# First scatter of a hypergraph layer made transposed, its node degrees summed on VectorE

## What was changed

The scatter takes the edge features as the stationary operand and the transposed incidence as the moving one, so its result has features in rows and 512 nodes in columns, in two banks. VectorE multiplies each bank by `Dn_wide`, the degrees' inverses along the columns in every partition. The degrees are summed on VectorE from the incidence and the first row of `adj` in every partition, mostly in the body before. ScalarE issues a store of Dn (512 values) to memory and a load that spreads it over all partitions (256 KB). The incidence of samples from 2 on is made by ScalarE as Sign, then Square, in place of one VectorE operation. `turn_low` now stands ahead of `z2_low` on VectorE, and `split_turn` ahead of `split_z2` on ScalarE.

```diff
+            def load_w_wide(s):
+                wait(eng, squares_added, 3 * s)
+                eng.dma_start(w_wide, adj[s, 0:1, :].to_broadcast([P, C])).then_inc(w_wide_loaded, 16)
...
-            def scale_mix(s):
-                eng.wait_ge(Dn_ready, s + 1)
-                wait(eng, y_lo_ready, 4 * s)
-                for t in range(NT):
-                    eng.activation(mix[:, t, :], ps[:, t, 0:D], ACT.Copy, scale=Dn[:, t:t + 1]).then_inc(mix_scaled, 1)
+            def store_degrees(s):
+                eng.wait_ge(Dn_ready, s + 1)
+                eng.dma_start(Dn_rows[s].rearrange("(t p) -> p t", p=P), Dn[:, :],
+                              allow_slow_non_contiguous=True).then_inc(Dn_row_stored, 16)
+            def spread_degrees(s):
+                eng.wait_ge(Dn_row_stored, 16 * (s + 1))
+                wait(eng, square_psum, s)
+                eng.dma_start(Dn_wide, Dn_rows[s:s + 1, :].to_broadcast([P, C])).then_inc(Dn_wide_loaded, 16)
+            def sign_incidence(s):
+                eng.wait_ge(adjT_ready, 4 * (s + 1))
+                eng.wait_ge(scatter2_psum, 2 * s)
+                eng.wait_ge(scatter1_psum, 2 * s)
+                eng.activation(incT[:, :, :], adjT[:, s % 2, :, :], ACT.Sign).then_inc(incT_signed, 1)
+                eng.wait_ge(incT_signed, s - PE_TRANSPOSED + 1)
+                eng.activation(incT[:, :, :], incT[:, :, :].bitcast(f32), ACT.Square).then_inc(incT_ready, 1)
...
 # ScalarE, body
                 normalise_X(r)
                 if first_layer:
+                    store_degrees(s)
                     split_edges(s, 0)
                 split_XT(r)
                 if first_layer:
-                    scale_mix(s)
+                    spread_degrees(s)
+                    split_turn(s)
                 split_z2(r)
-                if first_layer:
-                    split_turn(s)
...
                 if prepare:
                     split_x(s + 1)
+                    sign_incidence(s + 1)
...
+            def sum_degrees(s, tiles):
+                eng.wait_ge(w_wide_loaded, 16 * (s + 1))
+                wait(eng, squares_added, 3 * s)
+                eng.wait_ge(inc_ready, s + 1)
+                for t in tiles:
+                    wait(eng, D_summed, 4 * s + t)
+                    eng.tensor_tensor_reduce(degree_terms, inc[:, t, :].bitcast(f32), w_wide, 1.0, 0.0, ALU.mult, ALU.add,
+                                             D_sum[:, t:t + 1]).then_inc(D_summed, 1)
...
+            def scale_mixT(s):
+                eng.wait_ge(Dn_wide_loaded, 16 * (s + 1))
+                wait(eng, y_lo_ready, 4 * s)
+                for d in range(DT):
+                    eng.wait_ge(scatter1_psum, 2 * s + d + 1)
+                    eng.tensor_tensor(mixT[:, d, :], ps[:, MIXT_BANKS[d], :], Dn_wide, ALU.mult).then_inc(mixT_ready, 1)
...
 # VectorE, first sample
+                sum_degrees(0, range(NT))
+                degrees(0)
                 edges(0)
                 scale_w2()
-                degrees(0)
                 centre_w2()
+                scale_mixT(0)
                 turn_low(0)
...
 # VectorE, body
                 if first_layer:
-                    degrees(s)
-                if last_hop:
-                    if first_layer:
-                        last_stats(r - 1)
+                    scale_mixT(s)
+                    turn_low(s)
                 z2_low(r)
-                if first_layer:
-                    turn_low(s)
+                if last_hop and first_layer:
+                    last_stats(r - 1)
...
                 if prepare:
                     split_input(s + 1)
+                    sum_degrees(s + 1, (0, 1))
                 if first_layer:
                     residual_sum(s)
                 if prepare:
-                    transpose_incidence(s + 1)
+                    sum_degrees(s + 1, (2, 3))
+                    degrees(s + 1)
...
 # TensorE
             def scatter1(s):
...
-                for t in range(NT):
-                    product(ps[:, t, :], [(incT[:, e, tile(t)], edge_hi[:, e, :]) for e in range(NT)]
-                            + [(incT[:, e, tile(t)], edge_lo[:, e, :]) for e in range(NT)], scatter1_psum,
+                for d in range(DT):
+                    product(ps[:, MIXT_BANKS[d], :], [(edge_hi[:, e, tile(d)], incT[:, e, :]) for e in range(NT)]
+                            + [(edge_lo[:, e, tile(d)], incT[:, e, :]) for e in range(NT)], scatter1_psum,
...
-            def turn(s):
-                for t in range(NT):
-                    eng.wait_ge(mix_scaled, 4 * s + max(t + 1, DT))
-                    for d in range(DT):
-                        last = eng.transpose(ps[:, TURN_BANKS[d], tile(t)], mix[:, t, tile(d)], ident[:, :])
...
             def hidden(s):
-                wait(eng, z2_lo_ready, 4 * s)
...
                 for t in range(HT):
+                    if s > 0:
+                        eng.wait_ge(z2_lo_ready, 4 * (s - 1) + t + 1)
```

More of the change, by code:

```diff
@@ L99, in resnorm_hypergraph_attention_kernel @@
         node_lo = sb("node_lo", [P, NT, D], f32r)
-        edge_hi = sb("edge_hi", [P, NT, DE], f32r)
+        edge_hi = sb("edge_hi", [P, NT, D], f32r)
         edge_lo = sb("edge_lo", [P, NT, D], f32r)
@@ L110, in resnorm_hypergraph_attention_kernel @@
         square_sum = sb("square_sum", [P, C])
+        degree_terms = square[:, 0, :]
+        w_wide = square[:, 1, :]
+        Dn_wide = square_sum[:, :]
+        mixT = mix[:, :, :].rearrange("p t d -> p (t d)").rearrange("p (d n) -> p d n", n=C)
+        Dn_rows = nc.dram_tensor("Dn_rows", [B, C], f32).ap()
         X_pair = sb("X_pair", [P, 2, NT, D])
@@ L183, in resnorm_hypergraph_attention_kernel @@
         XT_BANKS = [4, 5]
-        TURN_BANKS = [0, 1]
+        MIXT_BANKS = [0, 1]
         W1T_BANKS = [4, 5]
@@ L237, in resnorm_hypergraph_attention_kernel @@
         scatter1_psum = sem("scatter1_psum")
-        turn_psum = sem("turn_psum")
         hid_psum = sem("hid_psum")
@@ L253, in resnorm_hypergraph_attention_kernel @@
         adjT_ready = sem("adjT_ready")
-        w_hi_ready = sem("w_hi_ready")
-        w_ready = sem("w_ready")
+        incT_signed = sem("incT_signed")
+        w_wide_loaded = sem("w_wide_loaded")
+        Dn_row_stored = sem("Dn_row_stored")
+        Dn_wide_loaded = sem("Dn_wide_loaded")
         x_hi_ready = sem("x_hi_ready")
@@ L269, in resnorm_hypergraph_attention_kernel @@
         Dn_ready = sem("Dn_ready")
-        mix_scaled = sem("mix_scaled")
+        mixT_ready = sem("mixT_ready")
         turn_hi_ready = sem("turn_hi_ready")
@@ L372, in layer0 @@
                 load_x(0)
+                load_w_wide(0)
                 for col, v in ((gamma_col, gamma), (beta_col, beta), (b1_col, b1)):
@@ L383, in layer0 @@
                 load_adj(1)
+                load_w_wide(1)
             def body(r, last_hop, first_layer, prepare):
@@ L392, in body @@
                     store_out(r - 1)
+                if prepare:
+                    load_w_wide(r + 2)
             def finish(r):
@@ L499, in split_edges @@
                 eng.wait_ge(Be_ready, s + 1)
-                wait(eng, scatter2_psum if conv == 0 else scatter1_psum, 2 * s if conv == 0 else 4 * (s + 1))
+                wait(eng, scatter2_psum if conv == 0 else scatter1_psum, 2 * s if conv == 0 else 2 * (s + 1))
                 for t in range(NT):
@@ L572, in split_turn @@
                 for d in range(DT):
-                    eng.wait_ge(turn_psum, 2 * s + d + 1)
-                    eng.activation(turn_hi[:, d * C:(d + 1) * C], ps[:, TURN_BANKS[d], :],
+                    eng.wait_ge(mixT_ready, 2 * s + d + 1)
+                    eng.activation(turn_hi[:, d * C:(d + 1) * C], mixT[:, d, :],
                                    ACT.Copy).then_inc(turn_hi_ready, 1)
@@ L622, in layer0 @@
                 split_w1()
+                store_degrees(0)
                 split_edges(0, 0)
                 copy_w2()
-                scale_mix(0)
+                spread_degrees(0)
                 split_turn(0)
@@ L784, in transpose_incidence @@
                 wait(eng, scatter2_psum, 2 * s)
-                wait(eng, scatter1_psum, 4 * s)
+                wait(eng, scatter1_psum, 2 * s)
                 eng.tensor_scalar(incT[:, :, :], adjT[:, s % 2, :, :], 0.0, None, ALU.not_equal).then_inc(incT_ready, 1)
[L787 to L790, removed]
             def edges(s):
@@ L810, in edges2 @@
                        .then_inc(edge_lo_ready, 1)
+            def sum_degrees(s, tiles):
[6 more added lines that the diff above has]
+                                             D_sum[:, t:t + 1]).then_inc(D_summed, 1)
             def degrees(s):
-                eng.wait_ge(scatter1_psum, 4 * (s + 1))
-                eng.reduce_sum(D_sum[:, :], ps[:, 0:NT, D:DE], axis=AX.X).then_inc(D_summed, 1)
-                eng.wait_ge(D_summed, s + 1)
+                eng.wait_ge(D_summed, 4 * (s + 1))
```

(31 more changed lines are left out.)

## What the kernel has to compute

```python
H = (adj != 0)                      # N x C x C
w = adj[:, 0, :]                    # weight of hyperedge e
Dn = 1 / einsum('nce,ne->nc', H, w) # 0 where the sum is not positive
Be = 1 / H.sum(axis=1)
m = Be[:, :, None] * einsum('nce,nch->neh', H, x)   # first gather
out = Dn[:, :, None] * einsum('nce,neh->nch', H, m) # first scatter
h = relu(out @ W1.T + b1)                           # hidden
```

## Where the time went without the edit

| what | value |
|---|---|
| profiled execution | 854.75 us, span 853.0 us |
| TensorE busy | 818.8 us, 96% |
| VectorE, ScalarE, GpSimd busy | 680.7, 495.6, 189.4 us |
| granted TensorE clock, mean | 0.991 |
| the eight transposes, all samples | x128, 16.6 us busy |
| two 512-column matmuls in a full stream | starts at 428.80, 429.25 and 429.71 us |
| four 256-column matmuls in a full stream | starts at 468.24, 468.70 and 469.18 us |
| ScalarE idle before the normalisation of X | 148.8 us in 16 samples |
| that normalisation in the sample of the rows below | starts 463.01, takes 1.09 us |
| store of 512 KB of output, issue to landing | 3.2 us median |
| load of 256 KB of blocks, issue to landing | 7.1 us median |
| chain that ended last | TensorE 81%, ScalarE 9%, GpSimd 4% |

### Its profile

The page is one execution under the profiler, slowest core; times in us unless marked ns, Lnnn a source line. Parts: engine busy times, 40 slices in busy tenths (PEclk is TensorE's granted clock), DMA queues, the critical chain, the costliest instruction groups (busy, mean ns, idle before and its releaser), DMA issues.

```text
span 853.0 us, 15825 instructions
## 1 busy us (share of the span) xinstructions
PE 818.8 (96%) x6016; PEld 773.5 (91%) x6016; DVE 680.7 (80%) x1681; ACT 495.6 (58%) x1039; POOL 189.4 (22%) x156
## 2 busy tenths in 40 slices
PE   6889999999999999999999999999999999999975
PEld 5779999989999998999989999998999999899964
DVE  4875988878798887879888787888878788887774
ACT  3547457393764739376483837738384673847452
POOL 2420223221122322112232212223221222321101
PEclk9989999999999999999999999999999999999998
DMA  9043061605115150521515042151604416100001
GB/s 278 13 82 42 11 90 50 100 4 128 19 51 100 50 100 1 124 27 50 100 50 100 1 116 34 50 99 50 100 2 109 40 51 99 47 4 1 26 1 49
DMA packets 145451, 52.26 MB, mean 61 GB/s; under 512 B 118240, under 2 KB 136800, under 8 KB 145376
## 3 DMA queue, kind: packets, MB, share of 16 engines
q1 hardware_dynamic: 143520, 49.17, 29.0%
q10 hardware_dynamic: 1856, 2.10, 0.7%
HBM read 42.87 MB, written 8.39 MB: 60 GB/s over the span
## 4 chain that ended last, share of the span: by engine, by line
PE 81%; ACT 9%; POOL 4%; DVE 3%; issue 2%; DMA 1%; ACTq 0%; POOLq 0%; DVEq 0%
PE ps L1107 74%; POOL square_sum L431 4%; ACT square L602 2%; PE ps L1179 2%; PE ps L1204 2%; ACT expo L557 2%; PE ps L1150 2%; ACT att_hi L568 1%; ACT expo L562 1%; ACT hid_hi L589 1%; PE ps L1225 1%; DMA adj_sb<-in_adj_dram 1%; ACT hid L591 1%; ACT z L581 0%; PE ps L1120 0%
## 5 line engine op out<-in xcount | busy, mean ns | idle before, releaser
L517 ACT ACTIVATE X_pair<-resid,shift,rstd 128x256 f32<-128x256 f32 x32 | 17.5, 594 | 148.8 <-POOL shift L442 148.8
L440 POOL TENSOR_TENSOR rstd<-var_eps,minus_half 128x4 f32<-128x4 f32 x16 | 30.4, 1901 | 260.1 <-DVE var_eps L874 260.1
L1107 PE MATMUL ps<-edge_hi,incT 128*128 128x256 f32 (+1 forms) x512 | 84.5, 287 | 0.8 <-DVE edge_lo L800 0.7
L1107 PE MATMUL ps<-node_hi,inc 128*128 128x256 f32 (+1 forms) x512 | 83.5, 285 | 1.7 <-ACT node_hi L607 1.7
L1107 PE MATMUL ps<-node_lo,inc 128*128 128x256 f32 x512 | 82.0, 282 | 0.0
L1107 PE MATMUL ps<-edge_lo,incT 128*128 128x256 f32 x512 | 81.7, 281 | 0.0
L693 DVE TENSOR_TENSOR att_lo<-expo,att_hi 128x512 fp32r<-128x512 f32 x64 | 73.5, 1187 | 4.2 <-ACT att_hi L568 3.6
L1107 PEld LDWEIGHTS ps<-node_hi,inc 128*128 128x128 f32 x512 | 70.5, 191 | 2.3 <-ACT node_hi L607 2.1
L1107 PEld LDWEIGHTS ps<-edge_hi,incT 128*128 128x128 f32 x512 | 70.5, 191 | 1.7 <-issue 0.9
L1107 PEld LDWEIGHTS ps<-node_lo,inc 128*128 128x128 f32 x512 | 70.6, 191 | 0.2 <-DVE node_lo L693 0.2
L1107 PEld LDWEIGHTS ps<-edge_lo,incT 128*128 128x128 f32 x512 | 70.0, 190 | 0.4 <-DVE edge_lo L808 0.2
(11 more groups left out here) (148 smaller groups left out, 2185.8 us busy)
## 6 DMA issues: line engine op xcount, KB each, us to landing
adj_sb<-in_adj_dram SPq DMA_DIRECT2D x16, 1024.0 KB, 5.5
adj_blocks<-in_adj_dram SPq DMA_DIRECT2D x56, 256.0 KB, 7.1
x_sb<-in_x_dram SPq DMA_DIRECT2D x16, 512.0 KB, 4.9
out_dram<-out_sb SPq DMA_DIRECT2D x16, 512.0 KB, 3.2
adjT<-in_L_gnn_W_dram ACTq DMA_DIRECT2D x2, 512.0 KB, 8.0
X_pair<-in_L_gnn_Wk_dram ACTq DMA_DIRECT2D x1, 768.0 KB, 10.8
z<-in_L_gnn_Wv_dram ACTq DMA_DIRECT2D x1, 256.0 KB, 11.4
z<-in_L_gnn_aw_dram SPq DMA_DIRECT2D x1, 256.0 KB, 6.3
```

The costliest lines, as they stand in the source:

```text
L440: eng.tensor_tensor(rstd0[:, :], var_eps0[:, :], minus_half[:, :], ALU.pow).then_inc(rstd0_ready, 1)
L517: eng.activation(X[:, t, :], resid[:, t, :], ACT.Identity, bias=shift0[:, t:t + 1], scale=rstd0[:, t:t + 1]).then_inc(X_ready, 1)
L1107: last = eng.matmul(dst[:, 0:width], stationary, moving, start=(n == 0), stop=(n == len(terms) - 1))
```

## Timing with the edit

Change in run time: +17.2%.

The changed kernel takes 1005.43 us (median of 4 runs, 1002.61 to 1008.87) where the kernel before, beside it, takes 858.26 us: a ratio of 1.172 (95% interval 1.167 to 1.178), far slower and far outside the predicted range. The profiled execution has a span of 1000.8 us against 853.0, so 147.8 us more.

What follows compares the result with a forecast made beforehand. TensorE, busy for 96% of the span, was taken to set the time. About 0.2 us gained a sample, 3 us over 15, against about 5 lost at the start gave 2 net lost: 860 us, range 847 to 877.

Steps and rivals of the forecast that it cites:

- the term of about 3 us for each of the two transfers: Degrees' store and 256 KB spread: about 3 us each, after the output store's 3.2, landing near 470.6.
- the block loads beside the store: At the degrees' store after the normalisation, block loads were said to keep the DMA engines full.
- at 464.1: Time in us on the earlier profile when the degrees were to be stored, after the normalisation.
- a copy half a microsecond late: VectorE's score copy, queued behind scaling and two low parts, comes near 473.2, half a microsecond later, eating remaining gain.
- its bad case: Late transfers of the degrees would cost 1 us a sample, 875 us in all.
- 0.87 us of transposes a sample: On TensorE, removing the eight transposes of the scatter's result frees 0.87 us a sample.
- at most 0.5 of it: Spread of scores cannot start much before 473.0, as VectorE copies scores at 472.73: at most 0.5 of 1.0 us real.
- the 0.2 us a sample: Net change forecast per sample after the first: about -0.2 us, 3 us over 15.
- Its good case: Both transfers land in 2 us each, score copy stays in place: a sample gains 0.8 us, kernel takes 850 us.
- the wide scatter: Transposed scatter on TensorE: 16 matmuls of 512 columns instead of 32 of about 256, saving about 0.1 us.
- Sums ahead of the edges and the scaling ahead of the hidden product: At the start: four sums (about 2.6 us) and degree steps, plus 1 to 2 for scaling; about 5 us lost.
- ScalarE's two passes for the incidence: In each sample, ScalarE's two incidence passes were said to fit in its 9 us of idle time.

## Looking back

### Why the prediction was wrong

**The main cause.** The kernel went from 858.26 to 1005.43 us because the 512 inverse degrees are written to memory one 4-byte number per piece. That store lands 10.3 us after its issue (8.7 at best), and only then can the spread start, which takes 4.3 more. VectorE waits for it before it copies the scores, and TensorE, the engine that sets the time, waits 117.6 us for that copy, 7.8 us a sample. With the same 2 KB written in 16-byte pieces the store landed in 3.8 us and the kernel took 868.74 us; with store and spread left out after the first sample it took 863.55. The 4-byte store therefore accounts for about 137 of the 147 us.

**The step that failed** was the term of about 3 us for each of the two transfers, taken from the store of 512 KB of output that lands in 3.2 us. The spread was near it (4.3), the store three times as long. The output store is in large pieces. A transfer of 4-byte pieces stood in the trace of the kernel before too: the load of gamma into a column, 2 KB, 10.5 us. It is a load and not a store, and it runs at the start beside large loads, of which one of 256 KB lands in 11.4 us; so that row alone could not have told what the store would take, but it was a reason not to put it at 3 us.

**The rest of the chain was right.** The prediction had the block loads beside the store, and the score copy in order behind the scaling on VectorE. The store was not issued late either: 2.1 us ahead of the transposes of X (549.06 and 551.15), where the forecast, at 464.1, has it 0.9 ahead of them (465.00). It forecast a copy half a microsecond late and, as its bad case, late transfers that cost 1 us a sample (875 us in all). The wait came out at 7.8 us a sample, 117.6 in all. What the order did is measured too: with the score copy put back ahead of the scaling, and the slow store kept, the kernel took 940.73 us.

**What was left out is the clock.** During the wait TensorE's granted clock falls from 1.00 to 0.50, and the spread and the products behind it start at 1.2 GHz. The spread and the six matmuls behind it, up to the hidden product, take 3.14 us (566.44 to 569.58) against 1.88 (483.28 to 485.16) with store and spread left out, 1.3 us more; over the 15 samples it is 22.9 us, 1.5 a sample. Together with the wait this is nearly all of the difference: 15 bodies take 886.7 us against 745.5 without the round trip, 141.2 more, of which 113 are longer waits for the score copy, 23 these slower matmuls, and 5 are not placed. The Trainium skill, page "TensorE: Matmul & The Clock Gate", Part 1, gives 1.2 GHz for an idle array and 2.4 GHz for a busy one; the trace agrees, with two 512-column matmuls in 1.00 us after the wait and in 0.47 us once the granted clock is back at 1.00.

**The gain was small, as forecast, but not by the forecast's terms.** The prediction frees 0.87 us of transposes a sample, lets at most 0.5 of it count because the score copy comes late, and then puts that copy another half microsecond later: these terms leave nothing, and the 0.2 us a sample that it sums up has no term of its own. Its good case, 0.8 us a sample and 850 us in all, goes beyond its own bound of 0.5. The runs bear out the bound: without the round trip the stretch from the transposes of X to the spread shrank by 0.5 us (8.40 to 7.90), so the rest of the 0.87 had filled the wait for the score copy, and 15 bodies shrank by 6.0 us, 0.4 each. For the wide scatter the prediction has 0.47 us both for two matmuls of 512 columns and for four of 256, which would save nothing; the starts in the full stream, 0.45 to 0.46 and 0.46 to 0.48, give its 0.1 us. Measured, the scatter takes 3.82 us against 3.85.

**The first sample was under-sized.** Sums ahead of the edges and the scaling ahead of the hidden product were put at 5 us. The first transposes of X came 12.9 us later (62.58 to 75.44). One of the four sums took 2.85 us instead of 0.7, so the scatter waited 5.6 us for the edges; the granted clock was 0.70 between 24 and 28 us, after that wait; the hidden product waited 5.0 us for the scaled high parts; and the transposes of X themselves waited 4.1 us for VectorE's part of X, where before they waited 2.3 us for ScalarE's. This is read from the trace, and no run took it apart. ScalarE's two passes for the incidence (1.92 us each) fit in its idle time, as forecast.

**Where the time of the store lies.** For the last sample's store the last packet starts at 905.5 us and the landing comes at 912.6, with a DMA share of 0.00 from 906 on; over all samples 7.7 us (median) lie between the last packet and the landing, and 1.5 us with 16-byte pieces. The Trainium skill, page "DMA: Bandwidth & Descriptors", section "Anatomy of one DMA — SWDGE (gpsimd) path", puts a fixed cost of about 2 us on a transfer, most of it the confirmation that the last byte has landed, and section "Latency and other measured facts" calls memory (HBM) the slowest target. The first figure is for transfers issued from GpSimd; those here are issued from ScalarE. The trace agrees about where the time lies. It does not agree with the size for 4-byte pieces, 8.7 to 11.9 us from issue to landing, and the measurement decides. The section "Specifications" of the page also says that below 512 bytes the engines do a read-modify-write. Both stores are below that bound and differ by 10.3 to 3.8 us, so the bound alone does not tell them apart. Why 4-byte pieces take so long behind their packets stays open.

### What to carry to other kernels

Before a transfer is put on the path of a sample, look for a row with pieces of the same kind, not of the same total, even if that row ran once at the start. A column of 4-byte numbers written to memory cost 8.7 to 11.9 us here, with other transfers beside it and without, and 3.8 us (median) as 16 bytes per partition. Where an engine waits for a transfer in order, put behind it only what needs it; and where TensorE is the bound, add to a wait the matmuls that follow it at half clock.

### What the runs showed of the hardware that was not expected

- The number of 4-byte pieces mattered little: 512 of them landed in 10.3 us and 128 in 8.8, while 128 pieces of 16 bytes landed in 3.8. The destinations of neighbouring 4-byte pieces are neighbouring addresses; whether they hold one another up there, or each such write is slow to confirm, was not tried.
- While a 4-byte store is on its way, other transfers are slower too. The block loads land in 8.6 us in the median (14.5 at most) in the changed kernel, against 7.1 (at most 9.2) in the kernel before. With the 16-byte store, and with store and spread left out after the first sample, they are back at 7.1 us. Of their 114,688 packets of 128 bytes, 253 took over 1 us (up to 6.9) beside the 4-byte stores, 2 beside the 16-byte stores and none in the kernel before:

```profile
adj_blocks<-in_adj_dram SPq DMA_DIRECT2D x56, 256.0 KB, 8.6
DMA to landing us min/median/max: 5.8/8.6/14.5
```

- A spread of 256 KB from one row landed in 4.3 us as 128 pieces of 2,048 bytes and in 9.2 us as 512 pieces of 512 bytes. Its cause stays open.
- The reduce on VectorE (a 128x512 multiply with a sum) runs as long as a plain product of that size, 692 ns in the median against 686 in the mean for the scaling, plus 82 ns to read the sum; its mean is 726 ns, since one of the 64, in the first sample, took 2.85 us.
